# A graph attention layer on one core: a row-by-row fetch for one slot of nearly every chunk, indices for two chunks at once

## The diff under test

All chunks but the first, the third and the last now have one slot that is fetched row by row. A round of four steps fetches four slots, one each step: SP 60 of its 128 rows (register blocks of 32 and 28) and ACT 68 (blocks of 24, 24 and 20). `own` has four buffers for three. The semaphores of a slot go by three parts (0 to 60, 60 to 94, 94 to 128). SP loads the indices of two chunks with one pair of DMAs, every other chunk, and POOL itself waits for `terms_ready`.

```diff
-OWN_A_ROUND = 3
-HALF = 64
-A_STEP = OWN_A_ROUND * HALF // ROUND_OF
+BY_SP = 60
+PARTS = ((0, BY_SP), (BY_SP, 94), (94, P))
 AT_ONCE = 32
+AT_ONCE_ACT = 24
...
-            def load_ids(t, b):
-                sp.dma_start(src_c[:, b, :], src[:, bass.ds(t * CHUNK, CHUNK)]).then_inc(src_in[b], 16)
+            def load_ids(m, b, chunks=2):
+                sp.dma_start(src_c[:, b, 0:chunks * CHUNK], src[:, bass.ds(m * (2 * CHUNK), chunks * CHUNK)]).then_inc(src_in[b], 16)
...
             def load_chunk(t, b, before, r, turn):
                 at_least(sp, terms_ready, t - 1)
+                if b == 0 and not (isinstance(t, int) and t < ROUND_OF):
+                    load_ids(before, r // 2, 1 if isinstance(t, int) and t == T - 1 else 2)
                 if not isinstance(t, int) or t >= 2:
-                    load_ids(t, b)
                     load_feats(t, b)
...
-                for at in (r * A_STEP, r * A_STEP + A_STEP // 2):
-                    starts = pick(at, A_STEP // 2)
+                for lo in range(0, BY_SP, AT_ONCE):
+                    size = min(AT_ONCE, BY_SP - lo)
+                    starts = pick(r * BY_SP + lo, size)
...
-                    for start, (j, run) in zip(starts, places(at, A_STEP // 2)):
-                        fetch(start, j, run)
+                    for i, start in enumerate(starts):
+                        fetch(start, r, lo + i)
...
             def gather_chunk(t, b, before, r, turn):
-                pool.wait_ge(src_in[b], 16 * (before + 1))
+                pool.wait_ge(src_in[r // 2], 16 * (turn + 1))
+                at_least(pool, terms_ready, t - 1)
                 pool.sem_inc(pool_past, 1)
                 last = isinstance(t, int) and t == T - 1
-                for c in range(CUT if last else CHUNK if own_of(t, r) is None else CHUNK - 1):
+                for c in range(CUT if last else CHUNK - 1 if has_own(t) else CHUNK):
...
-                for at in (step * A_STEP, step * A_STEP + A_STEP // 2):
-                    starts = pick(at, A_STEP // 2)
+                for lo in range(0, BY_ACT, AT_ONCE_ACT):
+                    size = min(AT_ONCE_ACT, BY_ACT - lo)
+                    starts = pick(step * BY_ACT + lo, size)
...
-                    for start, (j, run) in zip(starts, places(at, A_STEP // 2)):
-                        fetch(start, j, HALF + run)
+                    for i, start in enumerate(starts):
+                        fetch(start, step, BY_SP + lo + i)
```

More of the change, by code:

```diff
@@ L64, in gnn_kernel @@
     ROUNDS = T // ROUND_OF
-    OWN = ROUNDS * OWN_A_ROUND
+    OWN = ROUNDS * ROUND_OF
+    BY_ACT = P - BY_SP
     ROW_BYTES = 4 * W
-    assert T % ROUND_OF == 1 and 2 * HALF == P and OWN <= P
+    assert T == OWN + 1 and OWN <= P
     assert E == QP * QT * PIECE and RUN == T * CHUNK and T % 2 == 1 and N == KT * P and KT % (2 * GROUP) == 0
@@ L163, in gnn_kernel @@
         run_seed = sb("run_seed", [P, H])
-        src_c = sb("src_c", [P, 2, CHUNK], I32)
-        dst_c = sb("dst_c", [P, 2, SLOTS], I32)
+        src_c = sb("src_c", [P, 2, 2 * CHUNK], I32)
+        dst_c = sb("dst_c", [P, 2, 2 * CHUNK + 1], I32)
         seed_c = sb("seed_c", [P, 2, CHUNK, H])
@@ L170, in gnn_kernel @@
         own_sp = sb("own_sp", [1, 2 * P], I32)
-        own_act = sb("own_act", [1, OWN_A_ROUND * HALF], I32)
-        own_f = sb("own_f", [P, ROUNDS, OWN_A_ROUND])
+        own_act = sb("own_act", [1, ROUND_OF * BY_ACT], I32)
+        own_f = sb("own_f", [P, OWN])
         own_t = sb("own_t", [OWN, P], I32)
-        own = sb("own", [P, OWN_A_ROUND, W])
+        own = sb("own", [P, ROUND_OF, W])
         keep = sb("keep", [P, H, SLOTS])
@@ L259, in gnn_kernel @@
             sem("src_all_in"), sem("own_picked"), sem("own_turned"), sem("own_scaled"), sem("own_out"), sem("own_sp_in"), sem("own_act_in"))
-        own_in, sp_past, act_past = [pair(f"own_in{j}_") for j in range(OWN_A_ROUND)], sem("sp_past"), sem("act_past")
+        own_in, sp_past, act_past = [[sem(f"own_in{r}_{part}") for part in range(len(PARTS))] for r in range(ROUND_OF)], sem("sp_past"), sem("act_past")
         gmax_diag, gmax_spread, tail_max, tail_scale, tail_scaled, tail_sums, tail_row_in, merged_ready, merged_out = (
@@ L312, in slots_of, with has_own, gathered, part_of @@
             return 0, CHUNK
[L314 to L334, removed]
+        def has_own(t):
+            return not isinstance(t, int) or 1 <= t < T - 1 and t != 2
+        def gathered(t, b, before):
+            return (CHUNK - 1) * (before + 1) + (0 if b else 1 if isinstance(t, int) and t == 0 else 2)
+        def part_of(run):
+            return sum(run >= end for _, end in PARTS)
         def flat(ap):
@@ L362, in _ @@
             sp.dma_start(re_i[:, :], run_edges).then_inc(edges_in, 16)
-            def load_ids(t, b):
-                sp.dma_start(src_c[:, b, :], src[:, bass.ds(t * CHUNK, CHUNK)]).then_inc(src_in[b], 16)
-                sp.dma_start(dst_c[:, b, :], dst_runs[:, bass.ds(t * CHUNK, SLOTS)]).then_inc(dstc_in[b], 16)
+            def load_ids(m, b, chunks=2):
+                sp.dma_start(src_c[:, b, 0:chunks * CHUNK], src[:, bass.ds(m * (2 * CHUNK), chunks * CHUNK)]).then_inc(src_in[b], 16)
+                sp.dma_start(dst_c[:, b, 0:chunks * CHUNK + 1], dst_runs[:, bass.ds(m * (2 * CHUNK), chunks * CHUNK + 1)]).then_inc(dstc_in[b], 16)
             def load_feats(t, b):
@@ L404, in fetch @@
             def fetch(start, j, run):
-                sp.dma_start(own_bytes[run:run + 1, j, :], table_bytes[None, bass.ds(start, ROW_BYTES)]).then_inc(own_in[j][run // HALF], 16)
+                sp.dma_start(own_bytes[run:run + 1, j, :], table_bytes[None, bass.ds(start, ROW_BYTES)]).then_inc(own_in[j][part_of(run)], 16)
             def load_own(q):
-                sp.dma_start(own_sp[0:1, 0:OWN_A_ROUND * HALF].rearrange("p (j i) -> p j i", i=HALF),
-                             own_ids[None, bass.ds(q * OWN_A_ROUND, OWN_A_ROUND), 0:HALF]).then_inc(own_sp_in, 16)
+                sp.dma_start(own_sp[0:1, 0:ROUND_OF * BY_SP].rearrange("p (j i) -> p j i", i=BY_SP),
+                             own_ids[None, bass.ds(q * ROUND_OF, ROUND_OF), 0:BY_SP]).then_inc(own_sp_in, 16)
             sp.wait_ge(own_out, 16)
-            sp.dma_start(own_sp[0:1, :].rearrange("p (j i) -> p j i", i=P), own_ids[None, 0:OWN_A_ROUND:2, :]).then_inc(own_sp_in, 16)
+            sp.dma_start(own_sp[0:1, :].rearrange("p (j i) -> p j i", i=P), own_ids[None, 1:ROUND_OF:2, :]).then_inc(own_sp_in, 16)
             for i in range(TABS):
@@ L418, in _ @@
                 for i, start in enumerate(pick(at, AT_ONCE)):
-                    fetch(start, (at + i) // P * 2, (at + i) % P)
+                    fetch(start, 1 + (at + i) // P * 2, (at + i) % P)
             load_own(1)
@@ L448, in load_and_fetch @@
                     sp.sem_inc(sp_past, 1)
-                for at in (r * A_STEP, r * A_STEP + A_STEP // 2):
-                    starts = pick(at, A_STEP // 2)
-                    if at + A_STEP // 2 == OWN_A_ROUND * HALF and not (isinstance(t, int) and t == T - 2):
+                for lo in range(0, BY_SP, AT_ONCE):
+                    size = min(AT_ONCE, BY_SP - lo)
+                    starts = pick(r * BY_SP + lo, size)
+                    if r == ROUND_OF - 1 and lo + size == BY_SP and not (isinstance(t, int) and t == T - 2):
                         load_own(turn + 1)
-                    for start, (j, run) in zip(starts, places(at, A_STEP // 2)):
-                        fetch(start, j, run)
+                    for i, start in enumerate(starts):
+                        fetch(start, r, lo + i)
             fourwise(sp, T, load_and_fetch, store_running, lag=2, after=2)
@@ L523, in gather_chunk @@
             def gather_chunk(t, b, before, r, turn):
-                pool.wait_ge(src_in[b], 16 * (before + 1))
+                pool.wait_ge(src_in[r // 2], 16 * (turn + 1))
+                at_least(pool, terms_ready, t - 1)
                 pool.sem_inc(pool_past, 1)
                 last = isinstance(t, int) and t == T - 1
-                for c in range(CUT if last else CHUNK if own_of(t, r) is None else CHUNK - 1):
-                    gather(rows[:, b, c, :], table, src_c[:, b, c:c + 1]).then_inc(rows_in[b], 16)
+                for c in range(CUT if last else CHUNK - 1 if has_own(t) else CHUNK):
+                    gather(rows[:, b, c, :], table, src_c[:, r // 2, b * CHUNK + c:b * CHUNK + c + 1]).then_inc(rows_in[b], 16)
                 if last:
                     for c in range(CUT, CHUNK):
-                        gather(rows[:, b, c, :], table, src_c[:, b, c:c + 1]).then_inc(end_in, 16)
+                        gather(rows[:, b, c, :], table, src_c[:, r // 2, b * CHUNK + c:b * CHUNK + c + 1]).then_inc(end_in, 16)
             def gather_and_seed(t, b, before, r, turn):
@@ L600, in _ @@
             pe.wait_ge(own_picked, 1)
```

(43 more changed lines are left out.)

## The program it belongs to

```python
def reference(x, src, dst, edge_attr_64, W_node, W_edge, a):   # 12500 nodes x 128, 400000 edges sorted by dst
    h = jnp.maximum(_layernorm(x, axis=-1), 0.0)
    h = (h @ W_node.T).reshape(num_nodes, 4, 32)
    e = (edge_attr_64 @ W_edge.T).reshape(num_edges, 4, 32)
    att = jnp.sum(jnp.concatenate([h[src], h[dst], e], axis=-1) * a, axis=-1)
    att = jnp.where(att > 0, att, 0.2 * att)
    m = jnp.maximum(jax.ops.segment_max(att, dst, num_segments=num_nodes), 0.0)
    ex = jnp.exp(att - m[dst])
    deg = jax.ops.segment_sum(ones, dst, num_segments=num_nodes)
    denom = jax.ops.segment_sum(ex, dst, num_segments=num_nodes) + (num_edges - deg)[:, None] * jnp.exp(-m)
    w = ex / denom[dst]
    return x + jax.ops.segment_sum(w[:, :, None] * h[src], dst, num_segments=num_nodes).reshape(num_nodes, 128)
```

## The kernel as it stood

| | before |
|---|---|
| median of the runs | 4227.8 us |
| the profiled execution's own time | 4229.0 us |
| its span | 4226.6 us |
| POOL busy | 3162.0 us (75%) |
| DVE busy | 2334.2 us (55%) |
| ACT busy | 1297.9 us (31%) |
| PE busy | 784.0 us (19%) |
| row-by-row fetches, SP and ACT | 6016 and 5760 |
| gathers of rows by POOL | 3033 |

### Profiler output for the unedited kernel

How to read it: one execution, slowest core, us unless ns; L and a number is a source line. 1 busy time by engine, 2 the same in 40 slices (tenths; PEclk the granted TensorE clock), 3 DMA queues, 4 the chain that set the end, 5 groups by cost and what they waited for, 6 DMA issues and landing times.

```text
span 4226.6 us, 43637 instructions
## 1 busy us (share of the span) xinstructions
PE 784.0 (19%) x3577; PEld 765.8 (18%) x3577; DVE 2334.2 (55%) x3208; ACT 1297.9 (31%) x927; POOL 3162.0 (75%) x3343
## 2 busy tenths in 40 slices
PE   4202121212121212121212121111121121212110
PEld 4202121212121212121212121111121121212110
DVE  7115555556565656565656565656565555555553
ACT  3202333333232333232323232323232323233320
POOL 6777777777777777777777777777777777777757
PEclk7555555555555555555555555555555555555555
DMA  7404444444444444444444444454545454545444
GB/s 206 151 11 140 132 156 133 149 140 152 138 153 137 150 141 146 143 144 147 145 145 145 145 136 154 132 158 132 158 132 158 132 158 132 157 133 157 132 143 144
DMA packets 245762, 602.25 MB, mean 142 GB/s; under 512 B 129213, under 2 KB 153884, under 8 KB 228652
## 3 DMA queue, kind: packets, MB, share of 16 engines
q1 hardware_dynamic: 125560, 371.43, 24.6%
q0 software_dynamic: 108160, 224.91, 21.0%
q10 hardware_dynamic: 11700, 3.09, 0.4%
HBM read 361.50 MB, written 237.62 MB: 142 GB/s over the span
## 4 chain that ended last, share of the span: by engine, by line
POOL 44%; issue 23%; DMA 12%; ACTq 7%; SPq 7%; DVE 5%; PE 2%; ACT 1%; POOLq 0%; DVEq 0%
POOL rows L477 41%; DMA rows<-table,src_c 6%; DMA src_c<-in_src 5%; ACTq L677 5%; SPq L405 4%; POOL seeds L480 2%; ACTq L671 1%; POOL dump L477 1%; SPq L399 1%; PE banks L572 1%; DVE xn L840 1%; SPq L432 1%; PE banks L565 1%; DMA dump<-running,last_idx 0%; DVE top L903 0%
## 5 line engine op out<-in xcount | busy, mean ns | idle before, releaser
L477 POOL DMA_INDIRECT rows<-table,src_c x3033 | 2866.4, 945 | 931.3 <-issue 908.4
L611 PE MATMUL banks<-wscore,feat_c 128*128 128x8 f32 x3250 | 714.4, 362 | 3192.2 <-DVE banks L985 3170.5
L611 PEld LDWEIGHTS banks<-wscore,feat_c 128*128 128x128 f32 x3250 | 702.6, 331 | 3204.2 <-DVE banks L985 3013.6
L903 DVE TENSOR_TENSOR_SCAN sums<-fade_w,banks 128x3432 f32<-128x3432 f32 (+1 forms) x126 | 913.4, 7249 | 4.3
L686 ACT ACTIVATE expd<-expo 128x100 f32<-128x100 f32 (+1 forms) x126 | 36.0, 286 | 2462.5 <-DVE expo L970 2462.5
L702 ACT ACTIVATE dump<-sums 128x3300 f32<-128x3300 f32 (+1 forms) x126 | 774.0, 6143 | 0.3 <-DVE sums L903 0.3
L985 DVE TENSOR_TENSOR banks<-rows,banks 128x3300 f32<-128x3300 f32 (+2 forms) x126 | 743.7, 5903 | 0.0
L954 DVE TENSOR_TENSOR att<-att,own 128x4 f32<-128x4 f32 x92 | 15.5, 169 | 1070.9 <-DMA rows<-table,src_c 1070.9
L694 ACT ACTIVATE fade_w<-fade 128x3432 f32<-128x3432 f32 (+1 forms) x126 | 383.3, 3042 | 81.3 <-DVE fade L979 81.3
L955 DVE TENSOR_TENSOR att<-att,rows 128x100 f32<-128x100 f32 (+2 forms) x126 | 40.9, 324 | 396.7 <-DMA rows<-table,src_c 396.6
L477 POOL DMA_INDIRECT dump<-running,last_idx x98 | 99.9, 1020 | 31.7 <-issue 28.3
(11 more groups left out here) (147 smaller groups left out, 782.3 us busy)
## 6 DMA issues: line engine op xcount, KB each, us to landing
running<-dump SPq DMA_DIRECT2D x124, 1700.0 KB
feat_c<-in_feats SPq DMA_DIRECT2D x125, 832.0 KB
own<-table SPq DMA_DIRECT2D x6016, 0.5 KB
own<-table ACTq DMA_DIRECT2D x5760, 0.5 KB
rows<-table,src_c POOLq DMA_INDIRECT x3033, 2.5
rows<-in_x SPq DMA_DIRECT2D x21, 448.0 KB, 3.9
table<-tab SPq DMA_DIRECT2D x14, 462.0 KB, 5.2
out<-fade_w SPq DMA_DIRECT2D x14, 448.0 KB, 4.6
```

The source lines that it names most:

```text
L477: return pool.indirect_dma_start(to, None, rows_of, bass.IndirectOffsetOnAxis(ap=idx, axis=0))
L611: last = pe.matmul(banks[:, 7, SCORES + i * 2 * H:SCORES + (i + 1) * 2 * H], feat_c[:, b, i, :], wscore[:, :, :].rearrange("p a h -> p (a ...
L903: return dve.tensor_tensor_scan(dst_ap, factors, plus, 0.0, ALU.mult, combine)
```

## A guess before measuring

POOL's gathers bounded the kernel before, at 30.3 us a step; ACT's stream, 22.5 + 6.1 + 2.8 to 4.6 = 31.4 to 33.2 us, would then bound it. About 2 us in 120 steps, 240 us, gave 4470 us, range 4186 to 4600.

## On the chip

The edit cost 8.0% of the run time.

The changed kernel takes 4565.81 us (median of 4 runs, 4565.31 to 4567.59), the kernel before 4227.85 us in the same comparison. The ratio is 1.0801 with a 95% interval of [1.0787, 1.0814]: slower by 338 us, 2.8 us for each of the 120 steps of the chunk loop.

A forecast was written before the change was run, and what follows sets the result against it.

The forecast's parts named there:

- POOL's gathers set the pace, and 30 of them less are worth 37 us: Chunk loop: gathers at 1.25 us bound the kernel; 3033 to 3003 would save 37 us, 0.9%, if nothing else moved.
- ACT's stream as the floor: Chunk loop: ACT's in-order instructions need more than POOL's 30.0 us a step, costing about 2 us a step, 240 us.
- The price of the stream, 31.4 to 33.2 us a step: ACT's step: 22.5 us before, plus 6.1 for 20 fetches, plus 2.8 to 4.6 for one more block of register loads.
- the other side that the prediction had named: ACT's register loads partly overlap, its step fits into 30 us, all 30 gathers come off: 4190 us; chance of faster 0.25.
- the upper end of the sum: ACT's step with the added register loads at 4.6 us: 33.2 us.
- A fetch was priced at 0.30 us: ACT's row-by-row fetches: 0.30 us each, so 20 more a step add 6.1 us.
- The third block of register loads: ACT's step: one more block costs 4.6 us if like ACT's own, 2.8 us if like SP's.
- close to the limit but not over ACT: SP's step: 12 more fetches fit into some microseconds of room, so SP doesn't exceed ACT.
- Its room: SP's step: some microseconds of room, 6.7 us in the one step read.
- the 3.7 us reckoned: SP's step: the price of 12 more fetches.
- POOL slows down by waiting for the products: Chunk loop: late exponentials make DVE's products late, and POOL falls to ACT's pace, 1.1 to 2.9 us a step.
- The index load for two chunks takes nothing off the path: Chunk loop: this load and POOL's own wait gain nothing, since POOL idles for hardly anything but issue.

## Afterwards

### Why the prediction was right, and where its size was off

What was predicted: slower, 4470 us with a wide range of 4186 to 4600 us, because ACT's instruction stream would need 31.4 to 33.2 us a step where POOL needs 30.0. Measured: 4565.81 us, 338 us slower where 240 were forecast.

The main cause of the measured outcome is that ACT fetches 68 rows a step where it fetched 48. Its instruction stream has no room for them, so the exponentials come late and POOL falls back to ACT's pace. With ACT at 48 rows (the other 20 left unfetched) and all else as changed the kernel takes 4277.5 us, 288 us less than the changed kernel. With SP and ACT both at 48 it takes 4190.1 us, and from there ACT's 20 rows alone cost 241 us (4431.5 us), SP's 12 alone 87 us (4277.5 us), both together 376 us. The second cause is SP's 12 rows, which the prediction had put at nothing. It is also why the time is above the forecast: with ACT's 20 rows alone the kernel takes 4431.5 us, 39 us below the 4470 that were forecast, and SP's rows add 134 us to that.

The starts of ACT's instructions in the trace give its step from one exponential to the next. Means over the steps between 1500 and 3000 us; a fetch counts as spacing if it starts within 0.8 us of the one before, and as a gap otherwise (register loads, above all). A step from one exponential to the next that nothing but the stream holds still has 0.3 us behind its last fetch, or about 3.1 us where the loop returns:

| kernel | step | to the first fetch | spacing of fetches | gaps | from the last fetch on |
|---|---|---|---|---|---|
| before | 30.3 us | 3.0 | 14.9 | 4.8 | 7.6 |
| changed | 33.2 | 3.5 | 21.6 | 6.0 | 2.1 |
| changed, ACT 48 rows | 30.8 | 3.0 | 14.5 | 5.6 | 7.6 |
| changed, SP 48 rows | 32.1 | 3.0 | 21.2 | 6.9 | 1.1 |
| changed, indices a step earlier | 33.2 | 3.9 | 21.9 | 6.5 | 1.0 |
| changed, both 48 rows | 30.0 | 3.0 | 14.7 | 5.2 | 7.0 |
| the same, ACT held by four copies | 31.4 | 3.0 | 14.9 | 4.7 | 8.9 |

Point by point:

- **POOL's gathers set the pace, and 30 of them less are worth 37 us: right.** With both engines at 48 rows the kernel took 4190.1 us, ratio 0.9912 [0.9896, 0.9929]. In the changed kernel the gain is covered by the longer step.
- **ACT's stream as the floor: right.** With SP at 48 rows, or with the indices loaded a step earlier, all exponentials from 700 to 3700 us were held by ACT's own stream (93 and 90); in the changed kernel itself it was 37 of 90, as others also waited for DVE. And with both engines at 48 rows and ACT held for 8.6 us a step by copies, with no fetch added, the kernel went from 4190.1 to 4355.6 us: time in ACT's stream is enough to slow the kernel.
- **The price of the stream, 31.4 to 33.2 us a step: right in size for ACT's rows alone, its terms less so.** With SP at 48 rows ACT's 68 make a step of 32.1 us, near the middle, so the other side that the prediction had named, a step that fits into 30 us, is out. That the changed kernel's step, 33.2 us, is the upper end of the sum is luck: 1.1 us of it is waiting for DVE behind the last fetch (2.1 us for 1.1), which the sum doesn't have. A fetch was priced at 0.30 us, read from one row of 20; the mean spacing is 0.33 us, so that 20 more cost 6.7 us and not 6.1. The third block of register loads was priced at 2.8 to 4.6 us, read from SP's second block and ACT's; it lasts 1.5 us, and the gaps grew by 1.2 us a step. The sum left out two things. In one step of four ACT waits for its list of row numbers (3.5 for 3.0 us in the mean to the first fetch). And in one of four its stream stands still when the loop returns to its start: in the changed kernel from the end of the branch to the next instruction 2.6 us (median; for example 2151.48 to 2154.04). Before, that stretch lay in the room ahead of the exponential and cost nothing.
- **SP is "close to the limit but not over ACT", and so costs nothing: this step failed.** SP's step is indeed shorter than ACT's, but with SP alone at 60 rows it is already 30.8 us where POOL needs 30.0, 87 us over 4190; and beside ACT's 68 rows, SP's 12 add 134 us (4431.5 to 4565.8 us). Its room, from its last fetch to its next store, was read from one step as 6.7 us. In the kernel before it was 6.2 us in three steps of four and 0.2 us in the step with the loop's return, 4.6 us in the mean (700 to 3700 us). The timeline of SP has such a step, where the fetches end at 2078.18 and the store follows at 2078.40:

```profile
2070.08 8.10 SPq L405 DMA_DIRECT2D own<-table  x24
2078.40 0.39 SPq L432 DMA_DIRECT2D running<-dump  x1
```

With both engines at 48 rows SP's store waited 4.6 us a step for ACT (456.1 us in 3000). With SP at 60 and ACT at 48 that room is gone (3.3 us in 3000) and the step is 0.7 us longer. So the 12 rows, with their register loads, took 5.3 us of SP's stream and not the 3.7 us reckoned. Beside ACT's 68 rows, ACT's step has 1.1 us more behind its last fetch: there it waits again, for an exponent that DVE has late. A reading of this that no run isolates: the two streams depend on each other (SP's store waits for ACT's `dump`; ACT's exponential waits for DVE, thus for POOL, thus for SP's load of indices), each has one long step of four at a different place, and two streams of almost equal length in such a ring take longer than the longer one.
- **POOL slows down by waiting for the products: half right.** In the changed kernel its waits are put down to the indices (303.5 us of 3000). With the indices a step earlier they fell to 2.4 us, 307.0 us of waits for the products stood in their place, and the kernel gained 13 us. With ACT held by copies and no fetch added the wait for the indices came back (149.1 us), so it follows from a late ACT.
- **The index load for two chunks takes nothing off the path: right**, ratio 1.0001 [0.9991, 1.0011] when it is added to the kernel before alone.

What stays open is how the last part, the 47 us that SP's and ACT's rows cost beyond the sum of their own prices, splits between the ring of waits and the backlog of one DMA engine (below). That backlog is there with 60 and 68 rows and gone with either cut to 48, so the two go together in every run made; no run tells them apart. The traces show one way in which late loads cost time, though. ACT's list of row numbers is in 9.0 us after its issue (median, to the last packet) with the indices a step earlier, 8.6 us in the changed kernel, and 2.5 us with SP at 48 rows. With the indices a step earlier ACT then waits for the list in one step of four, 0.8 us a step in the mean (3.9 us for 3.0 to the first fetch). That is most of the 1.1 us a step by which this kernel is slower than the one with SP at 48 rows, and there no exponential waited for DVE.

The Trainium skill, page Perfetto Trace Analysis, section What "DMA-bound" means, lists the issuing engine's sequencer, a track solid with DMA slices, as one of the things that a DMA-bound kernel is bound on. This case agrees: in the changed kernel the DMA engines' mean busy share is 0.4 in most slices and their rate fell from 142 to 132 GB/s, while ACT's rows of fetches, with the register loads inside them, fill 26.7 of the 30.2 us between 2022.01 and 2052.17.

### What to carry to other kernels

Small DMAs issued by an engine that also computes cost that engine's instruction stream, not its busy time: here 0.33 us for each 528-byte row plus the register loads. The room for more is what stands between the last issue and the next instruction that others wait for, taken over a whole turn of the loop, with its longest step. Here 7.0 us stood there with both helpers at 48 rows, of which 1.1 stay even in a full stream (the loop's return and the last issue). So the room was about 6 us, 20 more rows on ACT asked for 8.1 (6.5 of spacing and 1.6 of gaps), and the step grew by 2.1 us. Before work is moved from the engine that bounds to two helpers, add up each helper's stream; here both came near or over the bound, and together they cost 47 us more than the sum of their own prices. And when a wait for a load appears on the bounding engine, ask who issues the load and what that engine was doing: loading it a step earlier here took 303.5 us of waits down to 2.4 and gained 13 us.

### What the runs showed of the hardware

The row-by-row fetches go through one of the 16 DMA engines. The trace names a packet's queue and not its engine, so this is worked out from the packets. A fetch is one data packet of 528 bytes, not spread over several. A load of 128 partitions moves in 128 packets, and in the changed kernel 120 of them come together and the last 8, one sixteenth, come late and alternate with packets of ACT's fetches (queue 10). Data packets of these two queues in the trace of the changed kernel (start in us of the span, queue, size, duration; packets of 4 bytes and of other queues left out):

```
2047.34 queue 10 528 B 28 ns
2047.36 queue  1 6656 B 253 ns
2047.62 queue  1 6656 B 262 ns
2047.88 queue 10 528 B 28 ns
2047.90 queue  1 6656 B 376 ns
2048.28 queue  1 6656 B 765 ns
2049.04 queue 10 528 B 28 ns
2049.07 queue  1 6656 B 253 ns
2049.32 queue  1 6656 B 253 ns
```

Each fetch of 28 ns stands behind two feature packets. From 700 to 3700 us no fetch packet that started among the last 8 packets of a feature load overlapped one of them by more than 9 ns. On different engines many of them would fall wholly inside a feature packet, as that takes 253 ns or more. The median delay of the last 8 packets of a feature load behind the 120th, from 700 to 3700 us:

| kernel | rows by SP and ACT | delay |
|---|---|---|
| before | 48 and 48 | 0.6 us |
| changed | 60 and 68 | 8.3 us |
| changed, indices a step earlier | 60 and 68 | 8.3 us |
| changed, ACT 48 rows | 60 and 48 | 0.5 us |
| changed, SP 48 rows | 48 and 68 | 0.6 us |
| changed, both 48 rows | 48 and 48 | 0.4 us |

So with 128 rows a step this DMA engine falls behind by 8 us, with 116 it doesn't. In the trace the index load issued at 2033.25 us had 120 packets moved by 2039 and the last 8 by 2046, and POOL resumed at 2048.45 after 5.85 us of idle time. The page of the profile has the packets of the two queues at 23.4% and 0.9% of 16 engines; such a mean hides one engine.

The Trainium skill, page DMA: Bandwidth & Descriptors, section "Why a DMA increments its semaphore by 16 and not by 1", states that a DMA of a 128-partition tile is spread over 16 DMA engines. The 8 late packets of 128, one engine's share, agree. The Trainium skill, the same page, section Queues, rings and completion order, says that a DMA engine round-robins between the queues it has work for, and drains a whole packet, typically about 9 to 17 descriptors, before it switches. The turns between the two queues agree; the length doesn't, as in the rows above the queue changes after a single row of 528 or 6656 bytes, and here the measurement decides.

Neither an ACT fetch nor an SP fetch got slower when both engines issued at once: its spacing was 0.33 us beside SP's fetches and 0.34 us alone for ACT, and 0.34 and 0.33 us for SP, in the changed kernel from 700 to 3700 us.

A loop's return to its start holds the instruction streams that issue the small DMAs. From the end of the branch to the next instruction SP stood still for 5.5 us in the changed kernel and 5.7 us in the kernel before, ACT for 2.6 and 2.5 us, POOL for 0.1 us and DVE for 0.2 us (medians from 700 to 3700 us, one return in four steps).
